# Attention of a hybrid layer: heads on two 64-partition halves, GpSimd negating the maximum and loading its own weight pieces

### What does this kernel compute?

```python
x = x + attn_a(layernorm(x))     # 32 heads of 8, 8 kv heads, rope, causal, then @ wo   <- the change acts here
x = x + ffn(layernorm(x))        # silu(gate) * up, then down; 256 -> 1024 -> 256
x = x + attn_b(layernorm(x))     # 16 heads of 16, causal
x = x + ffn(layernorm(x))
# attn_a, x is (2, 1024, 256):
q, k, v = rope(x @ wq), rope(x @ wk), x @ wv      # 4 query heads share one kv head
scores = q @ k.T / sqrt(8), -inf above the diagonal
out = softmax(scores) @ v
return out @ wo
```

### What was edited?

- **Layout.** Two heads of a group go to partitions 0 to 63 and two to 64 to 127 (48 rows of parts, zeros, and the maximum's three rows at 61 to 63 and 125 to 127). KT is loaded twice, once for each half. A matmul of S or T takes the 61 or 64 rows of one half, and neighbouring matmuls take different halves.
- **Units.** The diagonal tiles are grouped by head: of four query tiles the last alone, the first with the third, the second alone. A group has 40 units where it had 38.
- **Maximum.** The maximum's merge stays on VectorE; the negation and the three parts go to GpSimd, in five operations instead of four.
- **Loads.** 12 DMAs per chunk and group where there were 6, and the maximum goes in two DMAs instead of one. The first chunk's load of the next group stands ahead of the wait for this group's maximum.
- **Weights.** GpSimd starts the load of the next weight piece itself, after it has split one.

```diff
     units = []
-    for i in range(TILES):
-        full = i // 4
-        if full:
-            units += [(i, 0, [h], 0, NT) for h in range(HG)]
-        w = (i % 4 + 1) * P
-        if 2 * w <= NT:
-            n = NT // w if w != 3 * P else 1
-            units += [(i, full, list(range(h, h + n)), full * NT, w) for h in range(0, HG, n)]
-        else:
-            units += [(i, full, [h], full * NT, w) for h in range(HG)]
+    for c in range(CHUNKS):
+        first = c * CHUNK
+        if c:
+            for i in range(first, first + CHUNK):
+                units += [(c, h, [(i, 1, 0, NT, False)]) for h in HEAD_ORDER]
+        for tiles in ((first + 3,), (first, first + 2), (first + 1,)):
+            segments = [(i, 2 * c, c * NT, (i - first + 1) * P, True) for i in tiles]
+            units += [(c, h, segments) for h in HEAD_ORDER]
     return units
 
 
 UNITS = max_units()
-
-
-UNITS_OF_CHUNK = [[n for n, u in enumerate(UNITS) if u[0] // CHUNK == c] for c in range(CHUNKS)]
+WIDTH = [sum(w for _, _, _, w, _ in segments) for _, _, segments in UNITS]
+
+
+UNITS_OF_CHUNK = [[n for n, u in enumerate(UNITS) if u[0] == c] for c in range(CHUNKS)]
+FIRST_OF_CHUNK = [units[0] for units in UNITS_OF_CHUNK]
+LAST_OF_CHUNK = [units[-1] for units in UNITS_OF_CHUNK]
 
 
 def attention_a_plan():
...
         mask_wide = sb("mask_wide", [P, NT])
-        mx = sb("mx", [P, CHUNKS + 1, CHUNK, HG])
-        neg_rest = sb("neg_rest", [P, HG, CHUNK])
-        neg_m = sb("neg_m", [P, PARTS, HG, CHUNK], BF16)
+        mx = sb("mx", [P, CHUNKS + 1, HG, CHUNK])
+        neg_full = sb("neg_full", [P, 2, 2 * CHUNK])
+        neg_rest = sb("neg_rest", [P, 2, 2 * CHUNK])
+        neg_m = sb("neg_m", [P, 2, PARTS, 2 * CHUNK], BF16)
         mT = sb("mT", [PARTS * HG * CHUNK, P], BF16)
...
 
-            QT = att_a_sb("QT", [P, 3, CHUNKS, HG, NT], BF16)
+            QT = att_a_sb("QT", [P, 3, CHUNKS, HG // 2, NT], BF16)
...
@@ -364,50 +369,42 @@
                     for c in chunks:
                         done = aa.early if g + c == 0 else A_LOADED[g % 3]
                         t = slice(c * NT, (c + 1) * NT)
-                        for part, n, row in Q_RUNS_A:
-                            sp.dma_start(QT[row:row + n * DA, g % 3, c, :, :],
-                                         src[part * DA:(part + n) * DA, :, t]).then_inc(done, 16)
-                        for part, n, row in K_RUNS_A:
-
-                            sp.dma_start(KT[row:row + n * DA, g, t],
-                                         scratch_a[head + part * DA:head + (part + 1) * DA, t].unsqueeze(0)
-                                         .broadcast_to([n, DA, NT])).then_inc(done, 16)
+                        for top in range(2):
+                            for part, n, row in Q_RUNS_A:
+                                row += top * HEAD_ROWS
+                                sp.dma_start(QT[row:row + n * DA, g % 3, c, :, :],
+                                             src[part * DA:(part + n) * DA, 2 * top:2 * top + 2, t]).then_inc(done, 16)
+                            for part, n, row in K_RUNS_A:
+
+                                row += top * HEAD_ROWS
+                                sp.dma_start(KT[row:row + n * DA, g, t],
+                                             scratch_a[head + part * DA:head + (part + 1) * DA, t].unsqueeze(0)
+                                             .broadcast_to([n, DA, NT])).then_inc(done, 16)
 
                 def load_max(g, c):
 
                     sp.wait_ge(s.mT_copied, CHUNKS * g + c + 1)
-                    sp.dma_start(QT[MAX_ROW:MAX_ROW + PARTS, g % 3, c, :, :].rearrange("r h t -> r (h t)"),
-                                 mT[:, :]).then_inc(s.m_loaded, 16)
-
-                def load_weights(n):
-
-                    wait(sp, s_in.split_low, n)
-                    col = n * NT
-                    if col < 2 * KC * INTER:
-                        k, col = divmod(col, 2 * INTER)
-                        src = w_gate_up_in[k * P:(k + 1) * P, col:col + NT]
-                        dst = w_piece[:, :]
-                    else:
-                        m = (col - 2 * KC * INTER) // DIM
-                        src = w_down_in[m * P:(m + 2) * P, :].rearrange("(m p) n -> p m n", p=P)
-                        dst = w_piece[:, :].rearrange("p (m n) -> p m n", m=2)
-                    sp.dma_start(dst, src).then_inc(s_in.w_piece, 16)
-
+                    for top in range(2):
+                        row = top * HEAD_ROWS + MAX_A
+                        n = PARTS * 2 * CHUNK
+                        sp.dma_start(QT[row:row + PARTS, g % 3, c, :, :].rearrange("r h t -> r (h t)"),
+                                     mT[top * n:(top + 1) * n, :]).then_inc(s.m_loaded, 16)
 
                 store((0, CHUNK))
-                sp.wait_ge(s_in.pad, 3)
+                sp.wait_ge(s_in.pad, 2)
                 load(0, [0])
                 store((CHUNK, TILES))
                 load(0, [1])
-                for g in range(GROUPS_A):
+                load_max(0, 0)
+                load(1, range(CHUNKS))
...
 
+            nc.gpsimd.memset(KT[:, :, :].bitcast(F32), ONES_PAIR).then_inc(s_in.pad, 1)
             nc.gpsimd.memset(QT[:, :, :, :, :].bitcast(F32), 0.0).then_inc(s_in.pad, 1)
-            nc.gpsimd.memset(KT[0:MAX_ROW, :, :].bitcast(F32), 0.0).then_inc(s_in.pad, 1)
-
-            pool.wait_ge(s_in.values_one, 1)
-            pool.wait_ge(s_in.pad, 2)
-            nc.gpsimd.memset(KT[MAX_ROW:P, :, :].bitcast(F32), ONES_PAIR).then_inc(s_in.pad, 1)
-            pool.wait_ge(s_in.pad, 3)
 
...
+            load_weights(0)
+
+            def mask_diagonal(g, step):
+                off = OFF[step]
+
+                pool.wait_ge(aa.exp_done, g * (2 * STEPS) + 2 * step + 2)
+                pool.nop(nofuse=True)
+                t = PT[:, step % 3, :, off:off + P]
+                nc.gpsimd.affine_select(out=t, in_=t, compare_op=ALU.is_ge, fill=0.0, base=0,
+                                        pattern=[[0, HG], [1, P]], channel_multiplier=-1).then_inc(aa.masked, 1)
+                if g < W_GROUPS and step == DIAGONAL[3]:
+                    split_weights(W_EACH * g)
+                if 1 <= g <= W_GROUPS and step == DIAGONAL[0]:
+                    split_weights(W_EACH * g - 1)
+
+            def negate_max(g, c):
+
+                n = CHUNKS * g + c
+                if c:
+                    pool.wait_ge(aa.merged, g + 1)
+                else:
+                    pool.wait_ge(aa.s_reduced, len(UNITS) * g + len(UNITS_OF_CHUNK[0]))
+                m = mx[:, c, :, :].rearrange("p (b x) i -> p b (x i)", b=2)
+                nc.gpsimd.tensor_scalar(neg_full[:, :, :], m, -1.0, None, ALU.mult).then_inc(aa.neg_read, 1)
+
+                wait(pool, aa.mT_ready, n)
+                pool.wait_ge(aa.neg_read, n + 1)
+                nc.gpsimd.tensor_copy(neg_m[:, :, 0, :], neg_full[:, :, :]).then_inc(aa.neg_step, 1)
+                pool.wait_ge(aa.neg_step, 2 * n + 1)
+                nc.gpsimd.tensor_tensor(neg_rest[:, :, :], neg_full[:, :, :], neg_m[:, :, 0, :],
+                                        ALU.subtract).then_inc(aa.negated, 1)
+                pool.wait_ge(aa.negated, n + 1)
+                nc.gpsimd.tensor_copy(neg_m[:, :, 1, :], neg_rest[:, :, :]).then_inc(aa.neg_step, 1)
+                pool.wait_ge(aa.neg_step, 2 * n + 2)
+                nc.gpsimd.tensor_tensor(neg_m[:, :, 2, :], neg_rest[:, :, :], neg_m[:, :, 1, :],
+                                        ALU.subtract).then_inc(aa.neg_ready, 1)
+
+            for what, g, n in PLAN_A:
+                if what == "S" and n in LAST_OF_CHUNK:
+                    negate_max(g, LAST_OF_CHUNK.index(n))
+                elif what == "T" and n % 2 and n // 2 in DIAGONAL:
+                    mask_diagonal(g, n // 2)
 
...
                 def reduce_unit(g, n):
-                    i, half, heads, k0, w = UNITS[n]
-                    c = i // CHUNK
+                    c, h, segments = UNITS[n]
                     if n in (UNITS_OF_CHUNK[0][0], UNITS_OF_CHUNK[1][0]):
 
                         wait(dve, s.negated, CHUNKS * (g - 1) + c + 1)
+                    if segments[0][-1]:
+                        wait(dve, s.s_reduced, len(UNITS) * g + n - 1)
                     wait(dve, s.s_ready, len(UNITS) * g + n + 1)
...
+                    at = 0
+                    for i, slot, k0, w, diagonal in segments:
+                        src = PS[:, bank, at:at + w]
+                        top = mx[:, slot, h, i % CHUNK:i % CHUNK + 1]
+                        if diagonal:
+
                             last = nc.vector.tensor_tensor_reduce(
-                                out=masked[:, (len(UNITS) * g + n) % 2, x0 * w:(x0 + 1) * w], in0=PS[:, bank, x0 * w:(x0 + 1) * w], in1=mask_wide[:, NT - w:],
-                                scale=1.0, scalar=NEG, op0=ALU.add, op1=ALU.max,
```

(150 more changed lines are left out.)

3 lines of the change are left out of this document (removed).

### Where does the old version spend its time?

The page is one execution under the profiler, slowest core; times in us unless marked ns, Lnnn a source line. Parts: engine busy times, 40 slices in busy tenths (PEclk is TensorE's granted clock), DMA queues, the critical chain, the costliest instruction groups (busy, mean ns, idle before and its releaser), DMA issues.

```text
span 552.9 us, 8761 instructions; the slowest of 8 cores (544.2 to 552.9 us)
## 1 busy us (share of the span) xinstructions
PE 445.7 (81%) x3042; PEld 232.8 (42%) x3072; DVE 353.8 (64%) x1111; ACT 279.3 (51%) x423; POOL 88.2 (16%) x104
## 2 busy tenths in 40 slices
PE   0866868999999999999989998999764342488778
PEld 0432322333333333334324677889432100155577
DVE  3686879998989999999803465354555454453133
ACT  2572324566757676666776462161778201065532
POOL 9300110231414141404021000000500000000000
PEclk9895679999999999999999999999889566598879
DMA  7233101020101020110000000000014251000000
GB/s 189 74 92 102 52 21 32 7 72 5 60 20 56 21 53 26 39 38 4 0 3 1 1 1 0 1 1 1 15 43 92 82 111 67 21 3 3 1 2 19
DMA packets 27659, 19.75 MB, mean 36 GB/s; under 512 B 14560, under 2 KB 25696, under 8 KB 27424
## 3 DMA queue, kind: packets, MB, share of 16 engines
q1 hardware_dynamic: 26304, 18.74, 12.3%
q10 hardware_dynamic: 1312, 0.46, 0.3%
HBM read 14.65 MB, written 4.33 MB: 34 GB/s over the span
## 4 chain that ended last, share of the span: by engine, by line
PE 54%; DVE 17%; ACT 9%; DMA 9%; issue 8%; SPq 3%; ACTq 0%; DVEq 0%
PE PS L1329 15%; PE PS L1236 11%; PE PS L1203 8%; PE PS L1220 8%; DVE mx L861 5%; DMA KT_B<-scratch_k 4%; DVE masked L855 3%; DVE parts L749 2%; ACT parts L558 2%; PE PS L1458 2%; DMA w_qkv_a<-in_w_qkv_a 2%; PE PS L1446 2%; SPq L418 2%; PE PS L1244 2%; ACT attn_mem L562 1%
## 5 line engine op out<-in xcount | busy, mean ns | idle before, releaser
L613 ACT ACTIVATE work<-PS 128x1024 f32<-128x1024 f32 (+1 forms) x192 | 146.9, 811 | 84.6 <-PE PS L1220 83.4
L855 DVE CUSTOM_DVE_ANT_0 masked<-PS,mask_wide 128x128 bf16<-128x128 f32 (+3 forms) x256 | 112.8, 485 | 14.8 <-PE PS L1203 13.2
L1203 PE MATMUL PS<-KT,QT 96*128 96x512 bf16 (+3 forms) x384 | 111.2, 350 | 7.7 <-DVE mx L861 3.1
L1220 PE MATMUL PS<-QT,KT 128*128 128x512 bf16 (+3 forms) x360 | 87.9, 330 | 5.2 <-DMA QT<-mT 2.0
L861 DVE TENSOR_REDUCE mx<-PS 128x1 f32<-128x512 f32 x128 | 83.0, 684 | 7.8 <-PE PS L1203 7.2
L1236 PE MATMUL PS<-work,V 128*32 128x512 f32 (+3 forms) x768 | 82.8, 504 | 0.6 <-POOL work L513 0.2
L513 POOL TENSOR_SCALAR_AFFINE_SELECT work<-work 128x512 f32<-128x512 f32 x64 | 40.7, 635 | 224.3 <-ACT work L613 224.3
L1203 PEld LDWEIGHTS PS<-KT,QT 96*128 96x128 bf16 x384 | 32.5, 100 | 89.2 <-DVE mx L855 39.0
L1220 PEld LDWEIGHTS PS<-QT,KT 128*128 128x128 bf16 x384 | 35.3, 100 | 31.1 <-ACT work L613 7.0
L1432 PE MATMUL PS<-KT_B,QT_B 128*128 128x512 bf16 x42 | 19.4, 556 | 25.4 <-DMA KT_B<-scratch_k 24.3
L1329 PE MATMUL PS<-xnT_high,w_high 128*128 128x512 f32 (+1 forms) x96 | 35.9, 374 | 0.9 <-DVE xnT_low L803 0.6
(11 more groups left out here) (130 smaller groups left out, 691.3 us busy)
## 6 DMA issues: line engine op xcount, KB each, us to landing
scratch_a<-attn_mem SPq DMA_DIRECT2D x4, 512.0 KB, 3.3
w_piece<-in_w_gate_up SPq DMA_DIRECT2D x8, 256.0 KB, 2.5
QT<-scratch_a SPq DMA_DIRECT2D x16, 96.0 KB
scratch_k<-attn_mem SPq DMA_DIRECT2D x8, 192.0 KB, 3.6
KT_B<-scratch_k SPq DMA_DIRECT2D x2, 576.0 KB
x<-in_x SPq DMA_DIRECT2D x2, 512.0 KB, 8.9
QT<-scratch_a SPq DMA_DIRECT2D x16, 64.0 KB
w_piece<-in_w_down SPq DMA_DIRECT2D x4, 256.0 KB, 2.7
```

The lines of the kernel that those rows point to most:

```text
L613: nc.scalar.activation(PT[:, step % 3, 2 * half:2 * half + 2, off:NT], PS[:, 2 * half:2 * half + 2, off:NT], ACT.Exp, scale=SCALE_A).then_ ...
L855: last = nc.vector.tensor_tensor_reduce(out=masked[:, (len(UNITS) * g + n) % 2, x0 * w:(x0 + 1) * w], in0=PS[:, bank, x0 * w:(x0 + 1) * w] ...
L1203: last = nc.tensor.matmul(dst, QT[0:MAX_ROW, g % 3, i // CHUNK, h, i % CHUNK * P:(i % CHUNK + 1) * P], KT[0:MAX_ROW, g, k0:k0 + w], start= ...
L1220: last = nc.tensor.matmul(PS[:, h, off:NT], KT[:, g, j * P:(j + 1) * P], QT[:, g % 3, c, h, off:NT], start=True, stop=True)
```

### What were the times without the change?

| | |
|---|---|
| time, median of 3 runs | 555.49 us (554.63 to 557.57) |
| time of the profiled execution | 554.62 us |
| span of its slowest core (the profile's) | 552.9 us, the cores 544.2 to 552.9 us |
| TensorE busy | 445.7 us (81%) |
| VectorE busy | 353.8 us (64%) |
| ScalarE busy | 279.3 us (51%) |
| GpSimd busy | 88.2 us (16%) |

### Did it help?

Change in run time: +1.4%.

The changed kernel took 563.99 us (median of 4 runs, 563.68 to 564.15) against 556.32 us for the kernel before in the runs beside it: a ratio of 1.0139, 95% interval 1.0108 to 1.0171. The prediction was 541 us, range 531 to 551. A few executions fall into a slower state (e6's of 596.95 us: mean clock 0.74 to 0.78 on the cores of one die, 0.86 to 0.88 on the other), and the ratios leave those out.

What follows compares the result with a forecast made beforehand. VectorE and TensorE, nearly full together and handing over in a ring of three banks, were taken to bound attention a's steady part. Sum: 555.5 - 17 (periods) - 2 (last group) + 5 (start) = 541.5, say 541 us, range 531 to 551.

Steps and rivals of the forecast that it cites:

- the 17 us: Steady part of attention a: a period shorter by about 2.6 us, over the 6.5 periods between 77 and 263 us.
- Less VectorE work shortens the period by about 2 us: Steady part of attention a: negation off VectorE saves some 2.1 us a group, less overlap; the reductions stay.
- the two smaller operations of the negation: VectorE in attention a: the negation's other two operations, besides scaling and cast, add about 0.4 us a group.
- A pair of transposed scores side by side saves 3 to 4 us of TensorE a group: Steady attention a: paired matmuls on different row halves save TensorE 3 to 4 us; VectorE's 1.5 us waits shrink.
- Doubled loads and negation at the start: Start of attention a: load issue, 3.1 us a chunk, doubles and first negations on GpSimd take longer; 5 us lost.
- The last group gives 2 us: Last group of attention a, without S units and paced by ScalarE: 2 us gained.
- The rival named, GpSimd late for a mask and loads holding up the maximum, 562 us: Attention a: late GpSimd negation and doubled loads lose 2 us or more a group; about 562 us; chance of slower 0.07.

Runs made afterwards that it cites:

- e6: The changed kernel with GpSimd splitting both weight pieces of a group at a place where it is idle for 10 us; 565.15 us, ratio 1.0161.

### Why was the prediction wrong?

The time went the other way: 564.0 us, 1.4% slower, where 541 us was forecast. **The main cause of the miss is that a group's period in attention a stayed as it was, 28.66 us where it had been 28.71, so that the 17 us forecast from it did not come. What made the kernel slower is the start of attention a, 9.4 us late instead of 5: TensorE's granted clock is at 0.50 there for some 30 us longer, on top of a later first maximum.** (From 40 to 110 us the mean clock of the slowest core is 0.56, for 0.78 before; it is 0.50 or 1.00 at any moment of these traces, so at 0.50 for some 62 and 31 us of the 70.) The times are means of eight cores: by the second group's maximum the changed kernel is 9.4 us behind (114.2 against 104.8 us), the last group gives back 1.6 us, and attention a ends 7.6 us later. The forecast of 541.5 us, without the 17 us and with 9.4 us for 5, comes to 563 us.

- **Less VectorE work shortens the period by about 2 us: the step that failed most clearly.** VectorE did lose the work (28.0 to 25 us busy of 30), but it did not pace the steady part. With the negation alone moved to GpSimd in the kernel before, VectorE's busy time fell by 1.8 us of 30, the period went from 28.71 to 28.55 us and the time was 555.7 us, 0.3% above its own before. The chain of waits said so beforehand: TensorE's three main lines (28.0, 22.9 and 18.9%) make up 70% of it from 120 to 250 us. I read two high busy shares as two equal bounds and left the chain aside. In the sum, the two smaller operations of the negation come to 0.7 us a group by their lines, not 0.4, which changes nothing here. In the new layout the move does pay: putting it back on VectorE lengthened the period by 0.8 us and gave 572.5 us.
- **A pair of transposed scores side by side saves 3 to 4 us of TensorE a group: right for TensorE in kind, wrong for the period.** Where the engine waited for nothing, a pair of 512 columns took 0.22 us to the next start, for 0.43 before, and busy time fell from 29 to 27 us of 30. But the period stayed at 28.66 us. Three parts of what took the gain have a size. With the weight split moved away from there, the period was 27.94 us, 0.7 less: GpSimd, in its fixed order, runs a weight split, the issue of the next load and the five negation steps ahead of a mask that TensorE waits for. The clock fell back to 0.50 for single stretches of some 3 us (252 to 255 us on the slowest core); the periods of that core are 28.3 to 28.5 us without such a dip and 29.5 to 29.7 us with one, 0.3 us a period over all cores. And a group has 6 more changes of tile shape by the plan's order. At the 0.07 to 0.10 us for each that the kernel before showed when only its scores for the maxima went from 96 to 64 rows, that is an estimate of 0.4 to 0.6 us.
- **The clock at the start: not in the sum, 3.4 to 4.7 us.** The prediction took the clock as it was. After the change the granted clock was 0.50 from 60 to 100 us (0.50 to 0.59 over the eight cores), where the kernel before had 0.76 and 0.95. In these runs it goes with the matmuls that use half of the rows: the kernel before with only its scores for the maxima on 64 rows instead of 96 stayed at 0.50 there too, with TensorE busier than before (19.6 us of 20 from 80 to 100 us, for 17.3). In the changed kernel with these scores on 125 rows in the first two groups (their maxima are then those of two heads' summed scores, which alters no shape), the clock was 0.84 and 0.85, although tile shapes change more often. The second group's maximum came 4.7 us earlier, 3.4 us of it after the first maximum; the mean span of the cores fell from 558.5 to 553.7 us. That kernel was still 1.1% slower than its own before (560.6 us), so the clock alone isn't the slowdown. After the change TensorE was shown busy for all of 60 to 70 us, with its scores on half of the rows, and the clock stayed at 0.50; why, no run shows.
- **Doubled loads and negation at the start: 5 us expected, right in kind and about in size.** The first maximum came 4.2 us later and that of the first group's second chunk 7.3 us later. Cutting the loads in two in the kernel before moved the two by 2.4 and 4.2 us, and the negation alone on GpSimd by 0.5 and 1.5 us. Together that is 2.9 and 5.7 us, and the changed kernel with the scores for the maxima on 125 rows at the start was 2.9 and 5.8 us late there. A try with ScalarE's queue issuing half of the loads didn't bring the first scores forward.
- **The last group gives 2 us: right.** It gave 1.6 us.
- **What stays open.** The rest of the missing gain shows as TensorE and VectorE waiting for each other: between 100 and 300 us weight loads of the scores for the maxima waited 83 us for VectorE, where it was 40, and VectorE's reductions waited 26 us for TensorE, where it was 10. After the change the chain of waits has moved: its largest line is VectorE's reduction of tiles of 512 columns, 25.7% from 120 to 250 us, and once in every period eleven of them stand in it in a row for 6.68 us, where before the change there were at most two. By that chain a faster TensorE brings nothing in those 6.68 us. Whether the faster pairs, the new grouping of the diagonal units or the ring of three banks makes that was not tried.
- **The rival named, GpSimd late for a mask and loads holding up the maximum, 562 us:** the time is near, but for another reason, so the match is luck. The held up mask exists and costs 0.7 us a group, not 2 net, and the loads stand ahead in time.

Where TensorE waited for nothing, a pair of transposed scores and the next start after the change (before, such a pair starts at 213.14 us and the next matmul at 213.57):

```profile
210.87 0.38 PE L1239 MATMUL PS<-QT,KT 64*128 64x512 bf16 x2
211.09 0.38 PE L1220 MATMUL PS<-KT,QT 61*128 61x512 bf16 x1
```

The chain of waits after the change, 120 to 250 us, by line, and one of its pieces (start us, us, what):

```profile
by line: DVE mx L899 25.7%; PE PS L1255 20.0%; PE PS L1220 10.7%; issue 8.3%; PE PS L1239 5.2%; DVE masked L895 4.7%; POOL work L522 4.4%; ACT work L650 4.4%; POOL w_low L509 3.9%; PE PS L1264 2.4%; POOL w_piece L501 2.2%; POOL w_high L507
210.85 6.68 DVE mx L899 x11
```

The lines of the waits after the change, 100 to 300 us, that the point on what stays open speaks of (us in total, times, longest):

```profile
PEld PS L1220 <- DVE mx L895: 54.9, 98, 1.6
PEld PS L1220 <- DVE mx L899: 28.1, 56, 1.1
...
DVE masked L895 <- PE PS L1220: 13.5, 31, 1.2
DVE mx L899 <- PE PS L1220: 12.5, 13, 1.6
```

### What carries over to other kernels?

When two engines both look full, read the chain of waits before adding up what each would save: here it named TensorE for 70%, and 1.8 us taken from VectorE in every 30 us brought 0.16 us a period. After a change read it anew: here it then had VectorE and GpSimd in it, and the same negation off VectorE was worth 0.8 us a period. Splitting TensorE's array into halves was not free here even where the pairs did run side by side (0.22 us for 0.43): some 30 us more at a clock of 0.50, and an estimated 0.07 to 0.10 us for each change of tile shape. So look at the granted clock of every stretch, and count how often the program changes tile shape. A fixed cost at the start, read at its place, must be paid by a gain that some run has shown, not by a busy share.

### What did the runs show that was not expected?

- Taking the scores for the maxima of the kernel before from 96 rows to 64, with the same columns and the same products, made it 6.2% slower (590.3 us; the traced run, 581.5 us, 4.6%): 43 more changes of tile shape a group and 3.1 us more a period at full clock, and a clock of 0.50 until 100 us on the slowest core.
- Cutting each load into two in the kernel before, same bytes, cost 6.9% (594.3 us), because TensorE of its slowest core then waited for a load eight times, about once a group, 31.7 us in all.
- The granted clock did not follow TensorE's busy time: 0.50 at 19.6 us busy of 20 with the scores for the maxima on 64 rows, 0.95 at 17.3 us busy of 20 with them on 96 rows, the transposed scores being on 128 rows in both.
